# Queries, keys and values as three fp32r products of split operands, in another order of the turn

## The edit

The transposed rows, the transposed context, Wq and Wkv are each held as a high part (ScalarE's copy, rounded to fp32r) and a low part (VectorE's difference), and each product of them becomes three: high by high, low weights by high, high weights by low. The weights are split once at the start. In the turn the row transposes go from slots 0 and 1 to slots 2 and 3, both x1 transposes to slot 3, both query halves to slot 4, values' first half to slot 5; on VectorE the gates and the destinations of the group before go to slot 3 of the next turn, and the statistics and moments move one slot on. The b2 rows are loaded in the last turns, where their buffer has been moved behind the attention buffers, and a few small buffers share space.

```diff
...
             cg = first("cg", [P, G, D])
-            xT = first("xT", [P, KC, G * P])
-            cT = first("cT", [P, KC, G * P])
+            xT_hi = first("xT_hi", [P, KC, G * P], F32R)
+            xT_lo = first("xT_lo", [P, KC, G * P], F32R)
+            cT_hi = first("cT_hi", [P, KC, G * P], F32R)
+            cT_lo = first("cT_lo", [P, KC, G * P], F32R)
             q_d = first("q_d", [P, KC, G * P])
             k_d = first("k_d", [P, KC, G * P])
-            wq = first("wq", [P, KC, D])
-            wkv = first("wkv", [P, KC, 2 * D])
+            wq_hi = first("wq_hi", [P, KC, D], F32R)
+            wq_lo = first("wq_lo", [P, KC, D], F32R)
+            wkv_hi = first("wkv_hi", [P, KC, 2 * D], F32R)
+            wkv_lo = first("wkv_lo", [P, KC, 2 * D], F32R)
             bv_col = first("bv_col", [P, KC])
-            bv_b = first("bv_b", [P, KC, P])
             w2s = first("w2s", [P, HK, D])
...
             pT = first("pT", [P, 3, 2, QUADS, P])
+
+            staged = pT[:].rearrange("p a i j k -> p (a i j k)")
+            wq = staged[:, 0:KC * D].rearrange("p (k n) -> p k n", k=KC)
+            wkv = staged[:, KC * D:3 * KC * D].rearrange("p (k n) -> p k n", k=KC)
+            bv_b = staged[:, 3 * KC * D:3 * KC * D + KC * P].rearrange("p (k n) -> p k n", k=KC)
             o_t = first("o_t", [P, QUADS, STRIPS, ROWS])
...
         W_PLAN = (
-            (("next", "k", 0), ("next", "xT", 0)),
-            (("next", "xT", 1),),
-            (("next", "k", 1), ("tail", "x2T", 0)),
-            (("tail", "x2T", 1), ("tail", "logits", 0)),
-            (("next", "q", 0), ("next", "v", 0)),
-            (("next", "q", 1),),
+            (("next", "k", 0),),
+            (),
+            (("next", "k", 1), ("next", "xT", 0)),
+            (("tail", "x2T", 0), ("tail", "x2T", 1), ("next", "xT", 1), ("tail", "logits", 0)),
+            (("next", "q", 0), ("next", "q", 1)),
+            (("next", "v", 0),),
             (("tail", "ranks", 0), ("next", "v", 1)),
...
                     load_ctx(t + 2)
+                if max_batch(t, 2) is not None:
+                    less_max(max_batch(t, 2))
                 if 1 <= t + 2 < NG:
                     load_x(t + 2)
-                if max_batch(t, 2) is not None:
-                    less_max(max_batch(t, 2))
                 if t == NG - 1:
...
             act.activation(gate_tanh[:], gate_in[:], ACT.Tanh).then_inc(tanh_rdy, 1)
+            act.activation(wkv_hi[:], wkv, ACT.Copy).then_inc(wqkv_hi, 1)
+            act.activation(wq_hi[:], wq, ACT.Copy).then_inc(wqkv_hi, 1)
             act.activation(bq4[:], bqk[:, 0, :], ACT.Copy, scale=0.25).then_inc(act_step, 1)
...
                 act.wait_ge(w_full, W_NO["cT", g, c] + 1)
-                act.activation(cT[:, c], w_bank("cT", g, c), ACT.Copy).then_inc(cT_ev, 1)
+                act.activation(cT_hi[:, c], w_bank("cT", g, c), ACT.Copy).then_inc(cT_hi_rdy, 1)
...
                 act.wait_ge(w_full, W_NO["xT", g, c] + 1)
-                act.activation(xT[:, c], w_bank("xT", g, c), ACT.Copy).then_inc(xT_ev, 1)
+                act.activation(xT_hi[:, c], w_bank("xT", g, c), ACT.Copy).then_inc(xT_hi_rdy, 1)
...
                         queries_out(ahead, 0)
+                        queries_out(ahead, 1)
+                    if w == 5 and has_ahead:
                         values_out(ahead, 0)
-                    if w == 5 and has_ahead:
-                        queries_out(ahead, 1)
                     if w == 6 and has_ahead:
...
+            def ctx_low(g, c):
+                dve.wait_ge(cT_hi_rdy, KC * g + c + 1)
+                dve.tensor_tensor(cT_lo[:, c], w_bank("cT", g, c), cT_hi[:, c], ALU.subtract).then_inc(cT_ev, 1)
+
+            def x_low(g, c):
+                dve.wait_ge(xT_hi_rdy, KC * g + c + 1)
+                dve.tensor_tensor(xT_lo[:, c], w_bank("xT", g, c), xT_hi[:, c], ALU.subtract).then_inc(xT_ev, 1)
+
             def normal_x1(g):
...
             dve.memset(psO, 0.0).then_inc(psO_zero, 1)
+            dve.wait_ge(wqkv_hi, 1)
+            dve.tensor_tensor(wkv_lo[:], wkv, wkv_hi[:], ALU.subtract).then_inc(wqkv_lo, 1)
+            dve.wait_ge(wqkv_hi, 2)
+            dve.tensor_tensor(wq_lo[:], wq, wq_hi[:], ALU.subtract).then_inc(wqkv_lo, 1)
             dve.tensor_copy(base[:], erow[:])
-            dve.tensor_copy(bv_b[:], bv_col[:].unsqueeze(2).to_broadcast([P, KC, P])).then_inc(bv_rdy, 1)
+            dve.tensor_copy(bv_b, bv_col[:].unsqueeze(2).to_broadcast([P, KC, P])).then_inc(bv_rdy, 1)
             for t in TURNS:
...
                         normalize(proj_batch(t, w))
+                    if w == 3 and has_ahead:
+                        x_low(ahead, 0)
                     if 0 <= t < NG:
...
                         normal_x1(tail)
-                    if w == 1 and 0 <= tail - 1 < NG:
-                        destinations(tail - 1)
                     if w == 1 and tail == NG - KEPT:
                         kept_counts()
+                    if w == 3 and 0 <= tail - 1 < NG:
+                        gates(tail - 1)
+                        destinations(tail - 1)
+                    if w == 3 and has_ahead:
+                        x_low(ahead, 1)
+                    if w == 3 and has_tail:
+                        logits_out(tail)
                     if w == 3 and t == NG:
                         early_table()
-                    if w == 3 and has_tail:
-                        logits_out(tail)
-                    if w == 4 and has_after:
-                        statistics(after, range(G // 2))
+                    if w == 4 and has_tail:
+                        two_best(tail)
+                    if w == 5 and has_tail:
+                        picked(tail)
                     if w == 5 and has_after:
-                        statistics(after, range(G // 2, G))
+                        statistics(after, range(G))
+                    if w == 6 and has_after:
                         moments(after)
-                    if w == 5 and has_tail:
-                        two_best(tail)
-                        picked(tail)
+                    if w == 7 and has_after:
+                        ctx_low(after, 0)
+                        ctx_low(after, 1)
                     if w == 6 and has_tail:
...
                         first_weights(1, 1)
-                    if w == 7 and has_tail:
-                        gates(tail)
...
             moments2(LAST)
+            gates(LAST - 1)
             destinations(LAST - 1)
...
                     for k in range(KC):
-                        ins = pe.matmul(w_bank("v", g, j)[:, (b % 2) * D:(b % 2 + 1) * D], cT[:, k, b * P:(b + 1) * P], wkv[:, k, D:2 * D],
-                                        start=(k == 0), stop=(k == KC - 1))
+                        for n, (cs, w) in enumerate(((cT_hi, wkv_hi), (cT_hi, wkv_lo), (cT_lo, wkv_hi))):
+                            ins = pe.matmul(w_bank("v", g, j)[:, (b % 2) * D:(b % 2 + 1) * D], cs[:, k, b * P:(b + 1) * P], w[:, k, D:2 * D],
+                                            start=(k == 0 and n == 0), stop=(k == KC - 1 and n == 2))
                 ins.then_inc(w_full, 1)
...
                     if w == 3 and has_tail:
-                        x1_transposed(tail, 1)
+                        x1_transposed(tail, 0)
                     if pv_batch(t, w) is not None:
...
                         if t == -1:
-                            pe.wait_ge(w_ld, 16 * N_W)
+                            pe.wait_ge(wqkv_lo, 2)
                         keys(ahead, 0)
-                        x_transposed(ahead, 0)
-                    if w == 1 and has_ahead:
-                        x_transposed(ahead, 1)
                     if w == 2 and has_ahead:
                         keys(ahead, 1)
-                    if w == 2 and has_tail:
-                        x1_transposed(tail, 0)
+                        x_transposed(ahead, 0)
+                    if w == 3 and has_tail:
+                        x1_transposed(tail, 1)
                     if w == 4 and has_ahead:
                         queries(ahead, 0)
+                        queries(ahead, 1)
+                    if w == 5 and has_ahead:
                         values(ahead, 0)
-                    if w == 5 and has_ahead:
-                        queries(ahead, 1)
                     if t == NG - 1 and w % 2 == 0:
...
                         project(t, w, proj_batch(t, w))
+                    if w == 3 and has_ahead:
+                        x_transposed(ahead, 1)
                     if w == 3 and has_tail:
...
```

More of the change, by code:

```diff
@@ L94, in gated_xattn_moe @@
         bg_row = sb("bg_row", [P, E])
-        b2_row = sb("b2_row", [P, E, D])
         gate_in = sb("gate_in", [P, 2])
@@ L144, in gated_xattn_moe @@
         early_past = sb("early_past", [1, NE, E])
-        early_past_rows = sb("early_past_rows", [1, NE, E])
+        early_past_rows = early_over[:].rearrange("o e n -> o n e")
         tile_no = sb("tile_no", [1, LATER])
```

(24 more changed lines are left out.)

## What the kernel has to compute

```python
# attention: q from the normalized x, k and v from ctx
q = split_heads(layernorm(x) @ Wq + bq)
k, v = split_heads((ctx @ Wkv + bkv)[..., :D]), split_heads((ctx @ Wkv + bkv)[..., D:])
w = softmax(q @ k.T / sqrt(16) + mask)
x = x + tanh(g_xattn) * ((w @ v) @ Wp + bp)
# experts
xn = layernorm(x)
probs = softmax((xn @ Wg + bg) / 5.0)
vals, idx = top_k(probs, 2)
gates = onehot(idx) * vals / (sum(vals) + 1e-9)
h = gelu(xn @ W1[e] + b1[e])                    # hidden width 512
x = x + tanh(g_ffn) * sum_e gates[e] * (h @ W2[e] + b2[e])
```

## Baseline

| | before |
|---|---|
| median of three runs | 1074.06 us (1073.36 to 1077.55) |
| profiled execution, own time | 1071.04 us |
| its span | 1069.3 us |
| PE busy | 1005.8 us (94%) |
| DVE busy | 781.1 us (73%) |
| ACT busy | 624.7 us (58%) |
| POOL busy | 583.6 us (55%) |
| mean granted clock | 0.977 |

### Profiler output for the unedited kernel

How to read it: one execution, slowest core, us unless ns; L and a number is a source line. 1 busy time by engine, 2 the same in 40 slices (tenths; PEclk the granted TensorE clock), 3 DMA queues, 4 the chain that set the end, 5 groups by cost and what they waited for, 6 DMA issues and landing times.

```text
span 1069.3 us, 32439 instructions
## 1 busy us (share of the span) xinstructions
PE 1005.8 (94%) x11469; PEld 853.0 (80%) x11470; DVE 781.1 (73%) x2000; ACT 624.7 (58%) x1190; POOL 583.6 (55%) x453
## 2 busy tenths in 40 slices
PE   2899999999999999999989797999999999999993
PEld 1567777777777777777767697999999999999993
DVE  0257778887789777887778777777777777777772
ACT  1355555545555455554544585677777777777771
POOL 7324456556565555445442357655666566566654
PEclk9999999999999999999988899999999999999997
DMA  5444455545564454535363347554554555554543
GB/s 124 120 117 100 101 167 170 141 112 162 159 171 101 118 147 140 147 85 139 101 186 123 121 76 190 95 88 83 97 84 81 97 85 85 92 86 83 99 72 40
DMA packets 115581, 122.56 MB, mean 115 GB/s; under 512 B 22416, under 2 KB 100880, under 8 KB 115472
## 3 DMA queue, kind: packets, MB, share of 16 engines
q1 hardware_dynamic: 84048, 83.82, 30.2%
q0 software_dynamic: 26592, 36.46, 19.2%
q10 hardware_dynamic: 4832, 0.79, 0.4%
HBM read 56.12 MB, written 47.60 MB: 97 GB/s over the span
## 4 chain that ended last, share of the span: by engine, by line
PE 81%; DVE 7%; DMA 4%; issue 3%; SPq 2%; ACTq 1%; POOL 1%; DVEq 1%; ACT 0%; POOLq 0%
PE psX L1325 16%; PE psP L1339 16%; PE psX L1183 11%; PE psW L1270 5%; PE psP L1206 5%; PE psW L1263 5%; PE psP L1227 5%; PE psW L1279 5%; DMA out<-y,xt 3%; PE psW L1288 3%; PE psW L1310 2%; SPq L397 2%; PE psP L1219 2%; PE psW L1249 2%; PE psX L1190 2%
## 5 line engine op out<-in xcount | busy, mean ns | idle before, releaser
L605 POOL DMA_INDIRECT out<-y,xt x142 | 265.6, 1870 | 170.0 <-DMA out<-y,xt 131.5
L644 ACT ACTIVATE pT<-psX 128x1024 f32<-128x1024 f32 x128 | 130.9, 1023 | 142.1 <-PE psX L1190 142.1
L814 DVE TENSOR_REDUCE nm<-psX 128x8 f32<-128x1024 f32 x128 | 156.5, 1222 | 55.9 <-PE psX L1183 53.0
L715 ACT ACTIVATE hT<-psX,b1s 128x256 f32<-128x256 f32 x284 | 135.4, 477 | 104.6 <-PE psX L1325 104.5
L1325 PE MATMUL psX<-xe_hi,w1s_hi 128*128 128x256 f32 x568 | 162.6, 286 | 12.5 <-DVE xe_lo L1013 10.1
L1339 PE MATMUL psP<-w_hi,h_hi 128*128 x568 | 164.4, 289 | 0.0
L1325 PE MATMUL psX<-xe_hi,w1s_lo 128*128 128x256 f32 x568 | 162.0, 285 | 0.0
L1325 PE MATMUL psX<-xe_lo,w1s_hi 128*128 128x256 f32 x568 | 162.0, 285 | 0.0
L560 POOL DMA_INDIRECT routed_rows<-rows,dest_no x128 | 126.9, 991 | 64.2 <-issue 34.6
L1339 PE MATMUL psP<-w_lo,h_hi 128*128 x568 | 158.9, 280 | 0.0
L1339 PE MATMUL psP<-w_hi,h_lo 128*128 x568 | 158.5, 279 | 0.0
(11 more groups left out here) (181 smaller groups left out, 2112.6 us busy)
## 6 DMA issues: line engine op xcount, KB each, us to landing
xt<-routed_rows SPq DMA_DIRECT2D x71, 272.0 KB, 2.9
cg<-in_ctx SPq DMA_DIRECT2D x16, 512.0 KB
xg<-in_x SPq DMA_DIRECT2D x16, 512.0 KB
k_a<-k_d SPq DMA_DIRECT2D x128, 64.0 KB, 2.4
q_a<-q_d SPq DMA_DIRECT2D x128, 64.0 KB, 2.5
xr<-in_x SPq DMA_DIRECT2D x16, 512.0 KB
out<-xr SPq DMA_DIRECT2D x16, 512.0 KB
q_a<-m_sb SPq DMA_DIRECT2D x256, 2.0 KB
```

What stands on the lines that cost most here:

```text
L605: pool.indirect_dma_start(out, bass.IndirectOffsetOnAxis(ap=xt[:, k, a_, ID:ID + 1].bitcast(U32), axis=0), y[:, k % 2, a_, :], None, compu ...
L644: act.activation(pT[:, s % 3].rearrange("p i j k -> p (i j k)"), psT.rearrange("p i n -> p (i n)"), ACT.Exp).then_inc(p_rdy, 1)
L715: act.activation(hT[:, m], h, ACT.Gelu, bias=b1s[:, k % 2, m:m + 1])
L814: dve.tensor_reduce(nm[:, n % 2, 0:NH].rearrange("p (j i) -> p i j", i=STRIPS)[:, 2 * hf:2 * (hf + 1)], psS.rearrange("p i (j k) -> p i j ...
```

## Measured

Run time went up by 1.7%.

| | before | after |
|---|---|---|
| median of four runs | 1073.71 us (1067.33 to 1077.55) | 1093.91 us (1082.48 to 1100.56) |
| ratio | | 1.0169, 95% interval 1.0118 to 1.0219 |
| profiled execution: own time, span | 1071.04, 1069.3 us | 1091.44, 1089.7 us |
| PE busy | 1005.8 us | 992.0 us |
| DVE busy | 781.1 us | 830.4 us |

Medians are taken over all runs, ratios only over those within 1.5% of the fastest of the same kernel, so that the run of 1100.56 us is not in this ratio.

The account below looks back on a forecast made before the run. The prediction took TensorE to bound the attention stage (60.00 of 60 us busy). It took 24 us off 1074 for shorter products less waits, added 3 for the head, and forecast 1053 us, range 1036 to 1067.

Parts of the forecast that it names:

- Six split pieces save 2.2 us of TensorE a turn: Attention turn's six projection pieces: each split piece costs at most 1.4 us against 1.72, saving 2.2 us a turn, 35 over 16.
- The subtractions cost VectorE 2.7 us a turn: Attention turn: four new subtractions of 0.68 us raise VectorE's work from 27.6 to 30.3 us, beside 31.8 for TensorE.
- TensorE waits 0.7 us a turn for a late row maximum, which leaves 1.5 us: Fourth slot holds over 8 us of VectorE work, delaying the row maximum scores wait for; net gain 24 us in all.
- the 31.8 reckoned for TensorE: Attention turn: TensorE's forecast work after the change, 31.8 us a turn, beside 30.3 us for VectorE.
- The head grows by 3 us: Kernel start: two copies and two subtractions of weights between last weight load and first product add about 3 us.
- The expert stage keeps its length: Expert stage after attention, which already runs split products: no change in its length.
- The way to a slower end: Attention: VectorE keeps 3.5 us idle, turn stays 34 us, low-half waits add 0.3 us; 1081 us; slower by over 0.5%: 0.06.
- where the forecast had 24: Attention turns: 1.5 us a turn left after TensorE's waits, 24 us saved in all, before the head's 3 us.

## Afterwards

### Why the prediction was wrong

**The main cause.** The kernel became slower because the new order of VectorE's work puts its small picks where they can meet GpSimd's bias add of 2.36 us. One operation of 0.13 to 0.18 us then takes 2.6 to 3.1 us, the residual and the next row maximum come late, and TensorE idles for about 2 us. Behind three of the five waits in the eleven turns looked at, its clock fell to half for 6.8 us. These five turns take 36.6 to 39.9 us in place of 33 to 34. Left without that add alone, the changed kernel takes 1076.2 us in place of 1093.9, and its ratio to the kernel before goes from 1.017 to 1.005. The order alone, with the old fp32 products and no subtraction, meets the add in nearly every turn and takes 1105.5 us. The last 0.5% lie behind the attention turns: in the profiled executions these end 1.7 us earlier without the add than in the kernel before, and the rest takes 4.7 us more.

The Trainium skill, page "SBUF — State Buffer", section "Who interferes with whom", states that a VectorE instruction with two SBUF inputs contends with a GpSimd instruction that reads SBUF, and that the second to issue blocks until the first is done. The trace agrees on the contention: the 3.06 us comparison reads two tiles of SBUF and ends 0.06 us behind the add; row maxima, which read PSUM, keep their 1.2 us throughout. It does not show the order of issue, since in all five turns the operation that was held up starts 0.2 to 0.65 us ahead of the add's recorded start, and times on GpSimd are rough. In three of the five the one held up was a cast with a single input (mean 0.67 us, 0.18 without the add), and casts are among those that the section says can contend when their operands allow it.

Point by point:

- *Six split pieces save 2.2 us of TensorE a turn.* Right. A half of the queries takes 1.37 us in place of the 1.72 of an fp32 piece.
- *The subtractions cost VectorE 2.7 us a turn.* Right: 0.69 and 0.68 us each, though they also wait for ScalarE's copies (11.3 us in 38 of them). They are not what holds the turn.
- *TensorE waits 0.7 us a turn for a late row maximum, which leaves 1.5 us.* This is the step that failed, in two ways. In the plain turn taken apart the wait was 2.2 us and was for SyncE: 25 transfers issued one behind the other, 18.6 us from the maxima of slot 4 to the landing of those for slot 1, about as long as before. With eight of them issued by ScalarE plain turns went from 33.3 to 31.7 us, the 31.8 reckoned for TensorE, though the whole took 1088.5 us, with the same ratio as the change. In the long turns the wait was the collision above. The forecast counted what VectorE has to do and never asked what GpSimd does beside it.
- *The clock.* The forecast put nothing in its sum for a change of the clock, which stood at 0.977 as a mean. It went to 0.948 to 0.966. Span times mean clock, a rough measure of the time at full clock, is the same before and after (1039 to 1046 and 1040 to 1044 us), and 1030 to 1037 us with the bias add left out: by it the waits took up what the products saved, and the measured loss is time at half clock. The Trainium skill, page "TensorE: Matmul & The Clock Gate", section "HAM oscillation — how this bites in real kernels", tells of kernels in which TensorE waits for data, its clock falls and the next burst starts slow. The second falls here are of that kind, 2.10 us of idle time and then 6.8 us at half speed, though the waits in that section's example are longer, some 3 to 5 us, and though not each wait here had a fall behind it; the first falls, at the start of slot 4, have next to no idle time ahead of them (TensorE busy for 5.29 of the last 5.40 us in the turn taken apart).
- *The head grows by 3 us.* It did not: the first row maximum came 1.2 us earlier. The first product starts 4.8 us later (at 22.49 us and not at 17.73), and what stands between it and the first maximum is shorter by more than that; how much of this is the split products' was not taken apart.
- *The expert stage keeps its length.* Its tiles do; the hand-over grew by 6.3 us. The early tile table had moved behind VectorE's wait for the logits; with the table put back alone that stretch was 3.8 us shorter in one execution, though the total of that run (1096.4 us) does not show it.
- *The way to a slower end: VectorE as the pacemaker, 1081 us.* The forecast held it for the strongest way to a slower end. The kernel did become slower, but not so: with the subtractions still there and the queue shortened, plain turns took 31.7 us.

What stays open is the first fall of the clock, at the start of slot 4. With collision and queue both out of the way the kernel takes 1072.3 us, as much as the kernel before (ratio 1.001), and in seven of the eleven turns looked at the clock still falls once. There the attention turns end 7.4 us earlier than in the kernel before, where the forecast had 24, and the hand-over to the experts takes 4.9 us of that back. Three dense products more in each of 13 turns, put ahead of the place of the fall, did not prevent it (1088.1 us); put behind it they cost little (1075.7). That the bias add might be put elsewhere, ahead of the scatters, was not tried.

### What to carry to other kernels

A pipelined turn has as many pace-makers as it has in-order queues, the one that issues transfers included: before crediting a faster engine, take from the trace the length of each queue between two fixed points, not only its busy share. When small VectorE operations are moved, look at what GpSimd does at the new place, both in the plain turn and in one that came 2 us late. And where TensorE runs near full, price a wait by what the clock then does: of the turns with about 2 us of idle time, those with a second fall behind it took some 3 us more than those without.

### What the runs showed of the hardware that was not expected

A transfer issued by SyncE holds its queue for a time that hardly depends on its size: eight strips of 64 KB took 5.15 to 6.21 us, 0.64 to 0.78 us apiece, and four rows of maxima, 2 KB each, 2.12 us, 0.53 us apiece. ScalarE issued the same eight strips at no cost that the plain turn showed.

A wait of TensorE of about 2 us is at times followed by a fall of the clock and at times not: three of five waits of 1.8 to 2.3 us had one behind them in the kernel after, and nine of ten waits of 1.7 to 1.8 us in the one with the new order and fp32 products.

The clock falls to half with TensorE all but busy: for 5.29 of the 5.40 us ahead of the first fall of the long turn shown; and in the kernel before it falls at the same place of the turn. And the same added products, 0.65 us in each of 13 turns, cost 1.8% at one place of the turn and 0.5% at another.
